# Row sums of the first attention's softmax taken from ScalarE's accumulator instead of a VectorE reduction

## What was changed

In the first attention each of the 32 exponentials (16 heads, two batches) writes its row sum through `accum_out`. The eight VectorE totals of that attention leave SCHEDULE, and the order of everything else stays. The sums' reader there waits for the exponentials; the other two attentions keep their totals, and their counts of the semaphore are renumbered.

```diff
+ACCUMULATED = (0,)
@@ class Attention
+        self.accumulated = self.summed and index in ACCUMULATED
+        self.totalled = self.summed and not self.accumulated
@@ def softmax_and_values(p)
     if p.summed:
         stages = [stage.replace("evac", "first") for stage in stages]
+    if p.totalled:
         for c in range(NC):
             stages.insert(stages.index("exp%d" % c) + 1, "total%d" % c)
@@ SCHEDULE: 0total0of0 to 0total3of0 and 1total0of0 to 1total3of0 are gone, nothing else moves
@@
+TOTALLED = [a.index for a in ATTENTIONS if a.totalled]
@@ ScalarE: def score(t, c, b)
+                    elif a.accumulated:
+                        last = act.activation(prob[b][:, h, :], src, ACT.Exp, bias=bias, accum_out=sums[b][:, h:h + 1])
                     else:
                         last = act.activation(prob[b][:, h, :], src, ACT.Exp, bias=bias)
@@ VectorE: def sums_ready(a, half, b)
                 if a.summed:
-                    dve.wait_ge(totalled[b], NC * SUMMED.index(a.index) + (half + 1) * NC // HALVES)
+                    if a.accumulated:
+                        dve.wait_ge(exp_done[b], NC * a.index + (half + 1) * NC // HALVES)
+                    else:
+                        dve.wait_ge(totalled[b], NC * TOTALLED.index(a.index) + (half + 1) * NC // HALVES)
                     return sums[b][:, half_slice(half)]
```

More of the change, by code:

```diff
@@ L231 @@
 1turnof0 0max1of0 1act_takeof0 0clamp1of0 0max2of0 0exp1of0 1dve_takeof0 0max3of0 1q0of0 1q1of0 1v_keepof0 1q_keep0of0
[L232 to L284, removed]
-0inv_denom0of5 0max2of5 0spread0of5 1gelu0of4 0max3of5 1gelu1of4 1up1of4 1mix0of4 1mix1of4 1down0of4 1mix2of4 0exp2of5
@@ L286 @@
-1mix3of4 0exp3of5 0total2of5 1down1of4 0total3of5 0inv_denom1of5 0flip0of5 0spread1of5 1ff_sumof4 0flip1of5 0first0of5
-1stats_nextof4 0flip2of5 1aggr_nextof4 0first1of5 0flip3of5 1power_nextof4 0first2of5 0values0of5 1normof5 0first3of5
-1turnof5 0values1of5 1dve_takeof5 1act_takeof5 1biasof5 0values2of5 0spin0of5 1q0of5 0spin_keep0of5 1q1of5 0settle0of5
-1q_keep0of5 0spin1of5 1q_keep1of5 0values3of5 0spin_keep1of5 1score0of5 0settle1of5 1score1of5 0outof5 1max0of5
-1max1of5 1exp0of5 0sumof5 0stats_nextof5 1exp1of5 1flip0of5 0aggr_nextof5 1max2of5 0power_nextof5 1first0of5 1flip1of5
@@ L291 @@
-0normof6 1exp2of5 1max3of5 0turnof6 1values0of5 1total0of5 1first1of5 1flip2of5 1total1of5 1exp3of5 1values1of5
-1inv_denom0of5 0dve_takeof6 1spread0of5 1total2of5 0act_takeof6 1spin0of5 1flip3of5 1spin_keep0of5 1total3of5 0q0of6
-1first2of5 0kof6 1first3of5 1settle0of5 1inv_denom1of5 1spread1of5 0q_keep0of6 1spin1of5 0k_keep0of6 1values2of5
-1spin_keep1of5 1values3of5 0vof6 1settle1of5 1outof5 0v_keepof6 0k_keep1of6 0q1of6 1sumof5 0mask0of6 0mask3of6
-0q_keep1of6 1stats_nextof5 0mask1of6 0mask2of6 1aggr_nextof5 1power_nextof5 0score0of6 0score1of6 1normof6 1turnof6
@@ L296 @@
-1dve_takeof6 1act_takeof6 1biasof6 0max0of6 1q0of6 0max1of6 1kof6 1q_keep0of6 0clamp0of6 0max2of6 0exp0of6 1vof6
-0clamp1of6 1k_keep0of6 1mask0of6 1k_keep1of6 0exp1of6 1q1of6 0clamp2of6 1v_keepof6 0flip0of6 0max3of6 1q_keep1of6
-1mask1of6 1mask3of6 0exp2of6 0total0of6 1mask2of6 1score0of6 0clamp3of6 0total1of6 0exp3of6 1score1of6 0total2of6
-0flip1of6 1max0of6 0first0of6 0flip2of6 0first1of6 0flip3of6 1clamp0of6 0total3of6 1exp0of6 0values0of6 0inv_denom0of6
-0values1of6 0inv_denom1of6 0spread0of6 1max1of6 0spread1of6 0spin0of6 0first2of6 0biasof6 1flip0of6 1max2of6
@@ L301 @@
-0spin_keep0of6 0first3of6 1clamp1of6 0spin1of6 1clamp2of6 0settle0of6 1first0of6 0values2of6 1total0of6 0values3of6
-0spin_keep1of6 1exp1of6 1values0of6 0settle1of6 1max3of6 0outof6 1exp2of6 1clamp3of6 1total1of6 1flip1of6 0sumof6
-1exp3of6 1flip2of6 0stats_nextof6 0aggr_nextof6 1inv_denom0of6 1total2of6 0power_nextof6 1first1of6 1flip3of6
-1spread0of6 1first2of6 0normof7 1values1of6 1total3of6 1first3of6 1spin0of6 0turnof7 1spin_keep0of6 1inv_denom1of6
-1values2of6 0act_takeof7 0dve_takeof7 1values3of6 1spread1of6 0biasof7 1settle0of6 1spin1of6 0up0of7 1spin_keep1of6
@@ L306 @@
-1settle1of6 1outof6 0gelu0of7 0up1of7 1sumof6 1stats_nextof6 1aggr_nextof6 1power_nextof6 0down0of7 1normof7 0gelu1of7
-1turnof7 0down1of7 1dve_takeof7 1act_takeof7 1biasof7 1up0of7 0ff_sumof7 1up1of7 1gelu0of7 1down0of7 1gelu1of7
-1down1of7 1ff_sumof7
+1k_keep1of0 0flip0of0 0clamp2of0 1q_keep1of0 0clamp3of0 0exp2of0 1mask0of0 1score0of0 1score1of0 0exp3of0 0flip1of0
+0flip2of0 0denom0of0 1max0of0 0first0of0 0flip3of0 0inv_denom0of0 0first1of0 0spread0of0 0values0of0 0first2of0
+1max1of0 0values1of0 0first3of0 0spin0of0 0denom1of0 1clamp0of0 0values2of0 0inv_denom1of0 0spin_keep0of0 1max2of0
@@ new lines @@
+1exp0of0 0spread1of0 0values3of0 0spin1of0 0vof1 1clamp1of0 1max3of0 1clamp2of0 0settle0of0 0spin_keep1of0 1exp1of0
+0kof1 0settle1of0 1exp2of0 0outof0 1flip0of0 1clamp3of0 1denom0of0 1exp3of0 1inv_denom0of0 1flip1of0 0sumof0
+1spread0of0 1flip2of0 0stats_postof0 1first0of0 0aggr_postof0 1flip3of0 0square_postof0 1first1of0 0power_postof0
+1values0of0 1first2of0 1values1of0 1first3of0 1spin0of0 1denom1of0 1values2of0 1spin_keep0of0 1inv_denom1of0 0postof0
+1values3of0 1spread1of0 1spin1of0 1settle0of0 0turnof1 0v_keepof1 1spin_keep1of0 1vof1 1settle1of0 0act_takeof1
@@ new lines @@
+0biasof1 0k_keep0of1 1outof0 0k_keep1of1 0dve_takeof1 0q0of1 1sumof0 1kof1 0q_keep0of1 1stats_postof0 1aggr_postof0
+0mask0of1 1square_postof0 0q1of1 1v_keepof1 1power_postof0 0mask1of1 0mask3of1 1postof0 0q_keep1of1 1k_keep0of1
+0mask2of1 1turnof1 1k_keep1of1 0score0of1 1act_takeof1 1biasof1 1dve_takeof1 0score1of1 1q0of1 0max0of1 1q1of1
+1q_keep0of1 0clamp0of1 0max1of1 1mask3of1 1mask1of1 1q_keep1of1 1mask0of1 0exp0of1 0clamp1of1 1mask2of1 0max2of1
+1score0of1 0max3of1 1score1of1 0exp1of1 0clamp2of1 0clamp3of1 0flip0of1 1max0of1 0exp2of1 0flip1of1 1max1of1 0evac0of1
@@ new lines @@
+0exp3of1 0flip2of1 1clamp0of1 1max2of1 1exp0of1 1clamp1of1 0flip3of1 1clamp2of1 0evac1of1 0values0of1 0evac2of1
+1exp1of1 0values1of1 1flip0of1 0evac3of1 0values2of1 0lift0of1 1max3of1 0values3of1 1exp2of1 1flip1of1 1evac0of1
+0back0of1 0lift1of1 1clamp3of1 1evac1of1 1exp3of1 0back1of1 1flip2of1 0denom0of1 0denom1of1 0inv_denom0of1
+0inv_denom1of1 1values0of1 0share0of1 1values1of1 0share1of1 1evac2of1 0attendof1 1lift0of1 1flip3of1 0att_keepof1
+1values2of1 1evac3of1 0outof1 1values3of1 0sumof1 1back0of1 1lift1of1 0stats_postof1 1denom0of1 1back1of1
@@ new lines @@
+0aggr_postof1 1restof2 1inv_denom0of1 0power_postof1 1denom1of1 1inv_denom1of1 0gainof1 1share0of1 1share1of1 0postof1
+1attendof1 0restof2 0restof2 0stats_nextof1 1att_keepof1 0aggr_nextof1 1outof1 0power_nextof1 0normof2 1restof2
+1sumof1 0turnof2 0act_takeof2 0dve_takeof2 0biasof2 1stats_postof1 0kof2 1aggr_postof1 1gainof1 1power_postof1 0vof2
+1postof1 0k_roundof2 1stats_nextof1 0q0of2 0k_spreadof2 1aggr_nextof1 0v_roundof2 0k_partof2 0q1of2 1power_nextof1
+0q_keep0of2 1normof2 0q_keep1of2 0v_keepof2 1turnof2 0q_widen0of2 0q_widen1of2 1act_takeof2 1dve_takeof2 1biasof2
@@ new lines @@
+0score0of2 0score1of2 0max0of2 1q0of2 1vof2 0clamp0of2 1q_keep0of2 0max1of2 0exp0of2 1kof2 0clamp1of2 0max2of2 1q1of2
+1q_widen0of2 1k_roundof2 1q_keep1of2 1v_roundof2 1q_widen1of2 0clamp2of2 1k_spreadof2 1k_partof2 0invert0of2
+1v_keepof2 0exp1of2 0scale0of2 0max3of2 0weigh0of2 1score0of2 1score1of2 0clamp3of2 1max0of2 0exp2of2 0churn1of2
+0invert1of2 1max1of2 0scale1of2 0weigh1of2 1max2of2 1clamp0of2 0exp3of2 0invert2of2 0round0of2 0scale2of2 0round1of2
+0churn0of2 0churn0of2 0churn0of2 0churn0of2 0churn0of2 0flip0of2 0weigh2of2 0churn1of2 0churn1of2 0evac0of2 0churn1of2
@@ new lines @@
+1exp0of2 1clamp1of2 0invert3of2 0round2of2 0churn1of2 0churn1of2 0flip1of2 0press3of2 0flip2of2 0round3of2 1exp1of2
+0evac1of2 0flip3of2 0evac2of2 0values0of2 0values1of2 0evac3of2 0values2of2 1invert0of2 1clamp2of2 0values3of2
+1scale0of2 0averageof2 1weigh0of2 1exp2of2 1invert1of2 1max3of2 0outof2 1scale1of2 1clamp3of2 0kof3 1round0of2
+1weigh1of2 0sumof2 1exp3of2 1invert2of2 0stats_nextof2 1churn0of2 1churn0of2 1churn0of2 1flip0of2 0aggr_nextof2
+1round1of2 0power_nextof2 1evac0of2 1flip1of2 1scale2of2 0normof3 1weigh2of2 1invert3of2 1evac1of2 0turnof3 0vof3
@@ new lines @@
+0dve_takeof3 0act_takeof3 1press3of2 0k_roundof3 0q0of3 0v_roundof3 0k_partof3 0q1of3 0k_spreadof3 1round2of2
+1round3of2 0q_keep0of3 1flip2of2 0q_keep1of3 0v_keepof3 1flip3of2 0q_widen0of3 0q_widen1of3 1evac2of2 0score0of3
+0score1of3 1evac3of2 1values0of2 1values1of2 1values2of2 0max0of3 1values3of2 0clamp0of3 1averageof2 0exp0of3 0max1of3
+1outof2 0max2of3 1vof3 0clamp1of3 0clamp2of3 1sumof2 0exp1of3 0churnof3 0invert0of3 1stats_nextof2 0churnof3
+0scale0of3 0weigh0of3 1aggr_nextof2 0max3of3 0exp2of3 0invert1of3 1power_nextof2 0clamp3of3 0round0of3 0scale1of3
@@ new lines @@
+1normof3 0churn0of3 0churn0of3 0churn0of3 0churn0of3 0flip0of3 1kof3 0weigh1of3 0evac0of3 0exp3of3 0invert2of3
+1turnof3 0scale2of3 0round1of3 0values0of3 0weigh2of3 1dve_takeof3 0flip1of3 0evac1of3 1act_takeof3 0biasof3
```

(36 more changed lines are left out.)

## The program it belongs to

```
def rmsnorm(x, g):
    return x * jax.lax.rsqrt(jnp.mean(x * x, axis=-1, keepdims=True) + EPS) * g

q_norm = rmsnorm(query, g_q)
c_norm = rmsnorm(context, g_c)
Q = (q_norm @ Wq).reshape(B, Tq, H, hd).transpose(0, 2, 1, 3)
K = (c_norm @ Wk).reshape(B, Tc, H, hd).transpose(0, 2, 1, 3)
V = (c_norm @ Wv).reshape(B, Tc, H, hd).transpose(0, 2, 1, 3)
scores = jnp.einsum('bhqd,bhkd->bhqk', Q, K) * scale
scores = jnp.where(context_mask[:, None, None, :], scores, -jnp.inf)
attn = jnp.nan_to_num(jax.nn.softmax(scores, axis=-1), nan=0.0)
out = jnp.einsum('bhqk,bhkd->bhqd', attn, V)
out = out.transpose(0, 2, 1, 3).reshape(B, Tq, dm) @ Wo
return rmsnorm(query + out, g_out)
```

## The kernel as it stood

| | |
|---|---|
| time, median of 3 runs | 186.39 us (186.21 to 187.97) |
| the profiled execution: its own time | 183.28 us |
| its span on the slowest core | 181.3 us (the eight cores: 179.6 to 181.3) |
| TensorE busy | 153.4 us, 85% of the span |
| VectorE busy | 135.6 us, 75% |
| ScalarE busy | 116.1 us, 64% |
| GpSimd busy | 44.5 us, 25% |
| exponentials without accumulator, L963 | 128, mean 463 ns |
| exponentials with accumulator, L960 | 64, mean 507 ns, and 64 reads of the accumulator, mean 254 ns |
| row totals on VectorE, L1242 | 24, mean 676 ns |

### One profiled run, no edit

One profiled execution on the slowest core, in us unless ns is written; L12 is line 12 of the kernel. 1 busy time (PEld: TensorE's weight loads), 2 busy tenths in 40 slices (PEclk: granted clock), 3 DMA queues, 4 the chain that ended last, 5 costly groups with the idle time before them and its releaser, 6 DMA issues.

```text
span 181.3 us, 3816 instructions; the slowest of 8 cores (179.6 to 181.3 us)
## 1 busy us (share of the span) xinstructions
PE 153.4 (85%) x1335; PEld 116.7 (64%) x1335; DVE 135.6 (75%) x416; ACT 116.1 (64%) x394; POOL 44.5 (25%) x78
## 2 busy tenths in 40 slices
PE   1797999998977746987687999999987989989993
PEld 0476786765636613765456986799754857559892
DVE  7589998699678799689798497786649579992200
ACT  2336995289415899747937990399649339995350
POOL 4411013200024163902904621400201020222100
PEclk9999999999999999699999999999999999999999
DMA  5849461639953449100000000000000000000010
GB/s 110 216 166 304 153 198 51 196 91 347 305 190 94 154 139 332 54 0 5 0 0 0 4 2 0 4 0 2 0 4 0 0 4 0 0 5 0 0 33 29
DMA packets 7307, 14.46 MB, mean 80 GB/s; under 512 B 1016, under 2 KB 5624, under 8 KB 6904
## 3 DMA queue, kind: packets, MB, share of 16 engines
q1 hardware_dynamic: 6704, 13.85, 24.3%
q10 hardware_dynamic: 584, 0.36, 0.9%
HBM read 13.95 MB, written 0.26 MB: 78 GB/s over the span
## 4 chain that ended last, share of the span: by engine, by line
PE 43%; DVE 26%; ACT 19%; DMA 4%; POOL 3%; issue 3%; SPq 1%; DVEq 0%
PE ps L843 12%; ACT prob L963 9%; PE ps L858 8%; PE ps L656 5%; ACT prob L960 5%; PE ps L826 4%; DMA prob<-in_ctx 4%; DVE neg_max_raw L1190 3%; PE ps L759 3%; ACT probT L970 2%; DVE sums L1242 2%; DVE stats L1092 2%; POOL rstd L1357 2%; PE ps L709 2%; DVE probT L1233 2%
## 5 line engine op out<-in xcount | busy, mean ns | idle before, releaser
L963 ACT ACTIVATE prob<-ps,neg_max 128x128 f32<-128x128 f32 x128 | 36.0, 463 | 5.0 <-DVE neg_max L1190 3.1
L960 ACT ACTIVATE prob<-ps,neg_max,d_score 128x128 f32<-128x128 f32 x64 | 28.3, 507 | 4.4 <-DVE neg_max L1199 4.4
L1190 DVE TENSOR_REDUCE neg_max_raw<-ps 128x4 f32<-128x512 f32 x40 | 26.5, 678 | 0.9 <-PE ps L759 0.7
L843 PE MATMUL ps<-hT,w 128*128 128x128 f32 x192 | 22.5, 276 | 0.5 <-ACT hT L936 0.5
L843 PEld LDWEIGHTS ps<-hT,w 128*128 128x128 f32 x192 | 22.0, 192 | 1.2 <-ACT hT L936 0.8
L656 PE MATMUL ps<-hT,weights 128*128 128x128 f32 x128 | 18.4, 284 | 3.4 <-ACT hT L936 2.0
L774 PE MATMUL ps<-ident,prob 128*128 128x128 f32 x128 | 18.4, 279 | 2.8 <-ACT prob L963 2.6
L656 PEld LDWEIGHTS ps<-hT,weights 128*128 128x128 f32 x128 | 16.5, 194 | 6.3 <-ACT hT L936 3.7
L1357 POOL TENSOR_TENSOR rstd<-moments,power 128x1 f32<-128x1 f32 x14 | 7.9, 561 | 48.7 <-DVE moments L1098 48.7
L774 PEld LDWEIGHTS ps<-ident,prob 128*128 128x128 f32 x128 | 14.0, 141 | 6.8 <-ACT prob L963 5.6
L1242 DVE TENSOR_REDUCE sums<-prob 128x4 f32<-128x512 f32 x24 | 15.7, 676 | 1.4 <-ACT prob L963 1.4
(11 more groups left out here) (134 smaller groups left out, 283.5 us busy)
## 6 DMA issues: line engine op xcount, KB each, us to landing
weights<-in_attention_weights SPq DMA_DIRECT2D x5, 768.0 KB, 9.2
w<-in_L_xattn_ff_w SPq DMA_DIRECT2D x1, 2048.0 KB, 11.5
w<-in_L_xattn_w SPq DMA_DIRECT2D x2, 1024.0 KB, 10.7
rvec<-in_row_constants SPq DMA_DIRECT2D x1, 1664.0 KB, 10.5
weights<-in_attention_weights SPq DMA_DIRECT2D x48, 32.0 KB
w<-in_L_xattn_ff_w SPq DMA_DIRECT2D x1, 1024.0 KB, 16.0
weights<-in_attention_weights SPq DMA_DIRECT2D x2, 256.0 KB, 6.8
prob<-in_ctx SPq DMA_DIRECT2D x2, 128.0 KB, 4.6
```

The costliest lines, as they stand in the source:

```text
L843: last = pe.matmul(dst[:, j * S:(j + 1) * S], w1[f.index][:, kt, c0:c0 + P], hT[b][:, kt, :], start=(kt == 0), stop=(kt == KT - 1))
L960: last = act.activation(prob[b][:, h, :], src, ACT.Exp, bias=bias, scale=d_score[:, i:i + 1], accum_out=sums[b][:, h:h + 1])
L963: last = act.activation(prob[b][:, h, :], src, ACT.Exp, bias=bias)
L1190: dve.tensor_reduce(dst[b][:, hs], heads_of(chunk_bank(b, c)), AX_X, ALU.max, negate=True).then_inc(done[b], 1)
```

## Expected

The prediction took ScalarE's queue as the bound: 24 x 0.18 = 4.3 us, plus perhaps 0.3, less 0.83 us idle and some 0.3 us at TensorE, shifting the rest about 3.1 us, to 189.5 us, range 188.2 to 190.7.

## Measured

New time over old: 1.0147, so slower.

The kernel became slower: 186.56 us is the median of 20 runs, against 184.16 us for 20 runs of the kernel before. The ratio is 1.0147, with a 95% interval of 1.0127 to 1.0167; of 184.16 us that is 2.7 us (2.3 to 3.1). It is not the quotient of the two medians, because it leaves out slow runs, in which the cores of one die took longer at a lower granted clock or the time was over 1.5% above the fastest. The three runs of before that stand ahead of the prediction are among the 20 and lie high in them: their median is 186.39 us, 2.2 us above that of all 20.

The account below looks back on a forecast made before the run.

Parts of the forecast that it names:

- the outcome hangs on the engine for which the next stage waits: First attention's softmax: ScalarE and VectorE both full (5.00, 4.99 of 5 us), so the engine the next stage awaits decides.
- The rival: First attention: TensorE or VectorE sets the pace, VectorE's saved 5.4 us pays, about 186.0 us; within 1%: 12%.
- The price of an accumulated exponential: ScalarE, first attention: each exponential with the accumulator takes 0.18 us more, 0.44 against 0.26 us; 5.7 us for 32.
- The 0.26 us: ScalarE's spacing of exponentials without the accumulator, taken from 12 between 23.86 and 26.98 us.
- The term for the 24 heads: ScalarE from 18.7 us on, hardly waiting: 24 x 0.18 = 4.3 us pushes back everything behind.
- The 0.3 us for the first eight heads: ScalarE, first eight of the 32 exponentials: they add perhaps 0.3 us.
- 1.1 us off the delay: Behind batch 1's exponentials: 0.83 us idle before the inverses' copy and some 0.3 us waiting for TensorE absorb delay.
- The forecast shift of 3.1 us: Batch 1's output product, at 31.20 us before, moves back by about 3.1 us.
- VectorE's totals were put at 5.4 us: VectorE, first attention: dropping eight totals of 0.68 us each saves 5.4 us.
- the whole rest shifts with the output product: After batch 1's output product: TensorE's fixed order shifts the whole rest by about the same 3.1 us.
- The time of 189.5 us: Whole kernel: expected time 189.5 us, range 188.2 to 190.7 us; slower by over 1%: 84%.

## Afterwards

### Why the prediction was wrong

The cause of the slowdown: each of the first attention's 32 exponentials is followed by a read of ScalarE's accumulator, and a head then takes 0.344 us of that engine instead of 0.25 us. 24 of the 32 stand in a queue without a gap, at the end of which batch 1's copies, TensorE's products and batch 0's next queries and scores wait. From the first exponential to batch 1's output product a core took 18.39 us instead of 16.43 us. With the accumulator alone and VectorE's totals kept it took 18.38 us; with the totals alone left out it took 16.20 us on the four quickest cores.

- That the outcome hangs on the engine for which the next stage waits, and that this is ScalarE, was right. The accumulator alone cost what the whole change did. The rival, that VectorE or TensorE set the pace and the 5.4 us of totals pay for the accumulator, fell: leaving out the eight totals alone was worth 0.2 us in this stretch.
- The price of an accumulated exponential, 0.18 us, was the step that failed. It was put down to the accumulator's read, but the distance of 0.44 us was read off the quantised attentions, whose exponentials also take their scale from a tile. Measured were 0.344 us with the accumulator alone and 0.343 us with the scale operand alone, against 0.25 us with neither: half of the difference belonged to the operand. The 0.26 us that the forecast set against it held a pause of 0.1 us in twelve heads, a wait for row maxima that stood behind one of VectorE's totals. The term for the 24 heads was forecast as 4.3 us; 24 times 0.093 us are 2.2 us, and batch 1's copies started 2.1 us later.
- The 0.3 us for the first eight heads were wrong, though small. From the first exponential to the ninth it took 3.8 us before and after. With these eight alone accumulated, three of the four cores that no load of weights held took the old 16.43 us. The forecast's own sum did not carry them in full: 27.1 + 4.3 + 0.3 are 31.7 us, and it went on with 31.5.
- The forecast then took 1.1 us off the delay, 0.8 us where ScalarE waited for the last inverse and 0.3 us at TensorE. That was wrong as well. ScalarE still waits there, 0.60 us instead of 0.83 us, because the inverse comes through TensorE, whose values stand ahead of it and were delayed too. From the turning of the last inverse to the output product TensorE took about as long as before (1.34 us, before 1.41). The copies came 2.1 us later and the product 1.96 us, so less than 0.2 us went. The forecast shift of 3.1 us was a term twice too large, less a deduction that hardly came.
- VectorE's totals were put at 5.4 us by the length of one, 0.68 us; the two at the end took 1.20 us together, 0.60 us each. Nothing in the forecast hung on it.
- That the whole rest shifts with the output product was right on undisturbed cores. From batch 1's output product to the end it took 148.3 us before (core 1, 179.6 - 31.34) and 148.2 us after (core 1, 183.0 - 34.76).
- The time of 189.5 us was built on the 186.39 us of the three runs at hand, and 2.2 of the 2.9 us by which it is above the measured 186.56 us lie in that base. Against the same figure it meant 1.0167, and 1.0147 was measured. That closeness is luck: the stretch explains 1.96 us, 1.1%, of the 2.7 us (2.3 to 3.1) timed. No run isolated the other 0.3 to 1.1 us. The time is that of the slowest core, and the spans of all eight, averaged over runs, say a part: after the change the median core took 182.6 us and the slowest 184.5 us (18 of the 20 runs), in a later set of runs of the kernel before 180.9 and 182.4 us (16 runs). By this rough comparison of two sets the median core lost 1.7 us and the slowest 2.1 us. Inside the later set the accumulator alone, with the totals kept, moved the median core by 2.0 us (3 runs) and the scale operand alone by 2.2 us (5 runs), about as much as the stretch grew. What the traces show of the slowest core is the granted clock. On core 7 after and on core 3 before, the slowest ones of the two profiles, the piece from the output product to the end took 150.6 us (184.9 - 34.25) and 150.1 us (181.3 - 31.20) instead of 148.2 us. The windows of core 7 after, and behind them its chain of waits and that of core 1:

```profile
65.00:70.00 5.00, 2.21 (x18) 0.85 (x16) 3.94 (x12) 5.00 (x21) 2.20 (x4) 0.97 0.36 104
70.00:75.00 5.00, 4.30 (x26) 2.46 (x29) 4.46 (x13) 5.00 (x25) 2.17 (x3) 0.50 1.01 334
75.00:80.00 5.00, 4.33 (x29) 3.46 (x30) 3.74 (x14) 4.28 (x20) 3.25 (x5) 0.51 0.09 33
```

```profile
76.40 2.07 PE ps L830 x4
78.48 1.65 PE ps L660 x8
```

```profile
76.39 1.13 PE ps L830 x4
77.52 0.89 PE ps L660 x8
```

The granted clock is 0.50, 1.2 instead of 2.4 GHz, after a piece in which TensorE was busy 2.21 of 5 us (65 to 70 us); core 1 kept the full clock with 2.22 of 5 us there. While it lasts, the third attention's output product takes 2.07 us instead of 1.13, and the eight products behind it 1.65 instead of 0.89. Core 7 loses 2.4 us by it. One core of eight had a clock drop there in the profile of before that cost it 1.8 us (core 3), and two after (cores 2 and 7); two also with the accumulator alone, two with the scale operand alone, one with the totals alone left out, and none with the first eight heads or batch 1 alone. These are single executions. Whether a later start of that stage makes such drops more frequent stays open.

### What to carry to other kernels

A price is read only from an instruction that differs in nothing else: compare operand by operand before a mean or a distance is carried from one group of rows to another, and take the distance where no pause lies in it. Moving a reduction from a full VectorE to a full ScalarE is decided by which of them stands on the chain at that place and by what waits right behind it; the totals of busy time (3.6 us off, 3.3 us on) looked even, and the time went up by 1.5%. Where several engines are full together, as here, a delay put on one can show nearly in full (1.96 of 2.2 us), while a relief of another is worth only the little until the next one, here 0.2 us of 5.4.

### What the runs showed of the hardware

- A row sum taken with the exponential costs a second instruction on ScalarE, 0.09 us from its start to the next one's start, with a scale from a tile and without; a head of 128 columns came every 0.344 us instead of 0.25.
- A scale read from a tile cost the same 0.093 us, and the two add up: 0.44 us with both.
- Two of VectorE's sums over a chunk of four heads took 1.20 us, 0.60 us each; four reads of the accumulator make 0.37 us. In engine time the accumulator is the cheaper way; it lost here because of where the time lies.
- A load of the next attention's weights landed between 24.2 and 25.0 us on ten cores of three kernels (before, the totals left out, the first eight heads) and held TensorE's queue there. Core 0 with the first eight heads accumulated had begun 1.2 us before core 1 and lost 0.9 us of it in the stretch.
- A drop of TensorE's clock to 0.50 cost 1.5 to 2.4 us on the eight cores of five profiles where it fell on the dense products behind 74 us. Before, a drop of the same kind at 67.7 us (core 0) cost nothing: that core took 148.2 us (181.2 - 32.95) from the output product to the end.
